# Layer 2's edge network computed during layer 0, and layer 0 summed tile by tile

**Trace summary.** One profiled execution on the slowest core, in us unless ns is written; L12 is line 12 of the kernel. 1 busy time (PEld: TensorE's weight loads), 2 busy tenths in 40 slices (PEclk: granted clock), 3 DMA queues, 4 the chain that ended last, 5 costly groups with the idle time before them and its releaser, 6 DMA issues.

```text
span 2801.0 us, 48575 instructions
## 1 busy us (share of the span) xinstructions
PE 2432.5 (87%) x9372; PEld 1405.3 (50%) x9372; DVE 1993.5 (71%) x5444; ACT 1288.9 (46%) x3445; POOL 1464.5 (52%) x1459
## 2 busy tenths in 40 slices
PE   1977728888759999989987999999999995999987
PEld 1566612222236666544445777777777782333333
DVE  6599924444499999932125999999999975666647
ACT  1588800000056565531336777777777770111105
POOL 4777777777576666610021333333333315777742
PEclk9999969999979999999997999999999997999999
DMA  8422257777767777720003544444444415777761
GB/s 309 114 64 62 61 179 210 208 208 209 169 192 217 217 216 216 202 40 0 0 9 106 136 121 133 128 125 128 128 132 123 132 60 185 205 206 206 207 130 60
DMA packets 213287, 402.83 MB, mean 144 GB/s; under 512 B 99056, under 2 KB 100720, under 8 KB 213104
## 3 DMA queue, kind: packets, MB, share of 16 engines
q0 software_dynamic: 100352, 312.57, 39.9%
q1 hardware_dynamic: 107104, 79.54, 10.0%
q10 hardware_dynamic: 5776, 10.11, 1.0%
HBM read 337.74 MB, written 43.25 MB: 136 GB/s over the span
## 4 chain that ended last, share of the span: by engine, by line
PE 57%; DMA 11%; DVE 8%; issue 5%; DVEq 2%; ACT 2%; POOL 1%; SPq 0%; POOLq 0%; ACTq 0%
PE bank L1019 12%; PE bank L1224 9%; PE bank L1226 7%; DMA gath<-projected,idx 5%; DMA gath<-nodes,idx 4%; PE bank L1111 4%; PE bank L1098 4%; PE bank L1079 4%; PE bank L1196 2%; PE bank L1197 2%; PE bank L1184 2%; PE bank L1228 2%; DVE msg L1526 2%; PE bank L1053 2%; PE bank L1286 1%
## 5 line engine op out<-in xcount | busy, mean ns | idle before, releaser
L454 POOL DMA_INDIRECT gath<-nodes,idx x864 | 848.0, 981 | 727.7 <-issue 216.6
L1019 PE MATMUL bank<-gath,small 128*128 128x512 f32 x576 | 312.4, 639 | 104.5 <-DMA gath<-projected,idx 84.3
L809 ACT ACTIVATE scaled<-wbuf,slot 128x128 f32<-128x128 f32 x1152 | 364.4, 387 | 0.0
L1452 DVE TENSOR_TENSOR acc<-acc,bank 128x512 f32 x288 | 196.8, 683 | 217.0 <-PE bank L1019 216.7
L1019 PE MATMUL bank<-gath,wbuf 128*128 128x512 f32 x576 | 294.7, 619 | 49.7 <-DVE wbuf L1431 25.9
L441 POOL DMA_INDIRECT slots_by_dst<-stage_d,drow x256 | 271.3, 1060 | 115.2 <-issue 76.1
L454 POOL DMA_INDIRECT gath<-projected,idx x288 | 274.0, 951 | 88.9 <-PE bank L1019 56.6
L1226 PEld LDWEIGHTS bank<-prod,scaled 128*128 128x128 f32 x1728 | 238.1, 191 | 138.2 <-issue 138.2
L1224 PE MATMUL bank<-prod,scaled 128*128 128x512 f32 x576 | 294.5, 593 | 0.0
L1019 PEld LDWEIGHTS bank<-gath,small 128*128 128x128 f32 x576 | 88.6, 190 | 327.6 <-issue 231.2
L1226 PE MATMUL bank<-prod,scaled 128*128 128x128 f32 x1728 | 239.2, 275 | 0.0
(11 more groups left out here) (231 smaller groups left out, 4689.4 us busy)
## 6 DMA issues: line engine op xcount, KB each, us to landing
gath<-nodes,idx POOLq DMA_INDIRECT x864, 3.6
slots_by_dst<-pad_d SPq DMA_DIRECT2D x1, 11520.0 KB, 35.1
acc<-slots_by_dst SPq DMA_DIRECT2D x36, 320.0 KB, 3.1
last_parts<-last_hi SPq DMA_DIRECT2D x72, 128.0 KB
last_parts<-last_lo SPq DMA_DIRECT2D x72, 128.0 KB
stage_d<-in_edge_attr SPq DMA_DIRECT2D x32, 256.0 KB
nodes<-gath SPq DMA_DIRECT2D x32, 256.0 KB, 2.0
gath<-projected,idx POOLq DMA_INDIRECT x288, 3.7
```

Source lines behind the costliest of these rows:

```text
L454: pool.indirect_dma_start(gath[k][:, :], None, source, bass.IndirectOffsetOnAxis(ap=idx[:, h, k:k + 1], axis=0))\
L809: nc.scalar.activation(scaled[j % 4][:, m, :], oh2[:, k, :], ACT.Copy, scale=y[:, m:m + 1])\
L1019: nc.tensor.matmul(bank[j // 2 % 4][:, :], oh[:, k, :], gath[k][:, :], start=j % 2 == 0, stop=j % 2 == 1)\
L1452: v.tensor_tensor(at, at, bank[j // 2 % 4][:, :], ALU.add).then_inc(sem(f"L{L}_acc"), 1)
```

**Old kernel.**

- median of 3: 2809.38 us
- the profiled execution: 2803.46 us, span 2801.0 us
- busy: TensorE, VectorE, ScalarE, GpSimd: 87%, 71%, 46%, 52%
- mean granted TensorE clock: 0.963 of full speed
- layer 0's gathers: 393 to 755 us of the span, 288 of them
- layer 2's edges: about 1514 to 2266 us
- DMA: 402.83 MB, mean 144 GB/s

**Task.**

```python
# layer 0: project, weigh, sum by destination (row = src, col = dst)
h = einsum('nf,ef->ne', x, weight); out = segment_sum(vals[:, None] * h[col], row, 2048)
# layer 1: messages with edge features, then a two-layer network on the nodes
msg = relu(x[src] + edge_attr_64 @ W_e + b_e); aggr = segment_sum(msg, dst, 2048)
# layer 2: an edge network, independent of x, gives the weights of the products
h = edge_attr_8                                   # 8 -> 64 -> 64 -> 64
for W in (W_mlp1, W_mlp2, W_mlp3): h = SILU_2MOM * silu(h @ W / sqrt(W.shape[0]))
w1, w2, w3, w4 = split(h @ W_mlp4 / sqrt(64), 4)  # 4 x 128
m0 = concat([w1*s0*y0, w4*einsum('eum,em->eu', s1, y1)/sqrt(3)]); m1 = concat([w2*s0 (x) y1, w3*s1*y0])
o0, o1 = lin_irreps(segment_sum(m0, dst), segment_sum(m1, dst))
# layer 3: mean over neighbours
h = x @ W_self.T + (segment_sum(x[src], dst) / deg) @ W_neigh.T + bias; out = layernorm(h) * gamma + beta
```

**Modification.** The three inner layers of the edge network, for 34 of the 36 halves, run in layer 0's loop: each half's slots are loaded again from DRAM, turned, sent through the layers, split, and the two parts stored to DRAM (four transfers of 128 KB); layer 2 loads them with one transfer a half. The last two halves are computed ahead of layer 2's loop. Layer 0's own slots (sorted by source) are now padded to 128 instead of 256, which makes 272 tiles, each with its own bank and its own accumulation. In every fourth tile of layer 0 ScalarE writes the weighted high part and VectorE the remainder, and two single-pass matmuls replace the fp32 one.

```diff
@@ -36,7 +36,11 @@
 PADS = ST - ET
 TURNS = ST // U
 ETURNS = ET // U
-G_ALL = 16 * ST // H8
+ST0 = E // P + NT
+TURNS0 = ST0 // U
+HALVES = ST // H8
+HALVES0 = 2 * TURNS0
+G_BASE = {0: 0, 1: 16 * ST0 // H8, 2: 16 * (ST0 + ST) // H8, 3: 16 * (ST0 + 2 * ST) // H8}
...
+
+            def load_chunk(H, h):
+                wait(sp, sem("mlp_ef"), H - 1)
+                gate(sp)
+                sp.dma_start(chunk[:, h], slots_d_v[:, bass.ds(H * H8, H8), :]).then_inc(sem(f"chunk{h}"), 16)
+
+            def store_hidden(H):
+                sp.wait_ge(sem("mlp_low"), H + 1)
+                gate(sp)
+                for e in range(2):
+                    for r, part in enumerate((last_hi, last_lo)):
+                        sp.dma_start(hidden_d[bass.ds(H, 1), 64 * r:64 * r + 64, e, :], part[64 * e:64 * e + 64, :].bitcast(F32))\
+                            .then_inc(sem("mlp_st"), 16)
+
+            load_chunk(0, 0)
+            load_chunk(1, 1)
+
+            def hidden0(i):
+                for h in range(2):
+                    if not isinstance(i, int) or i < TURNS0 - 1:
+                        load_chunk(i * 2 + h + 2, h)
+                    store_hidden(i * 2 + h)
+
+            turns(sp, TURNS0, hidden0)
+            sp.wait_ge(sem("mlp_ef"), HALVES0)
...
             def stack2(i):
                 for h in range(2):
                     H = i * 2 + h
-                    sp.wait_ge(sem("L2_low"), H + 1)
-                    gate(sp)
-
                     wait(sp, sem("L2_w"), (H - 1) * H8)
                     gate(sp)
-                    for e in range(2):
-                        for r, part in enumerate((last_hi, last_lo)):
-                            sp.dma_start(last_parts[h][e][64 * r:64 * r + 64, :].bitcast(F32),
-                                         part[64 * e:64 * e + 64, :].bitcast(F32))\
-                                .then_inc(sem(f"L2_stack{h}"), 16)
-
-            turns(sp, TURNS, stack2)
+                    sp.dma_start(last_parts[h][:, :, :].bitcast(F32), hidden_d[bass.ds(H, 1), :, :, :])\
+                        .then_inc(sem(f"L2_stack{h}"), 16)
+
+            sp.wait_ge(sem("mlp_st"), 64 * HALVES0)
+            stack2(0)
+            for H in range(HALVES0, HALVES):
+                store_hidden(H)
+            sp.wait_ge(sem("mlp_st"), 64 * HALVES)
+            with sp.Fori(1, TURNS - 1) as i:
+                stack2(i)
+            stack2(TURNS - 1)
...
+            act.wait_ge(sem("s_m0"), 1)
+            mlp_weights(load, early, "s_w")
+
+            def dense_ef(i, hh):
+                at_h = ahead(i, hh, 2, TURNS0)
+                if at_h is None:
+                    return
+                turn, h, H = at_h
+                act.wait_ge(sem(f"chunk{h}"), turn * 16 + 16)
+                wait(act, sem("mlp_tr"), H)
+                nc.scalar.activation(ef_rows.rearrange("p (t c) -> p t c", t=H8), chunk[:, h, :, EA:ROW], ACT.Copy)\
+                    .then_inc(sem("mlp_ef"), 1)
+
+            def turned_ef(of, H):
+                act.wait_ge(sem("mlp_tr"), H + 1)
+                wait(act, sem("mlp_z"), H * 3 - 2)
+                nc.scalar.activation(of.efT, bank[7][:, 0:P], ACT.Copy).then_inc(sem("mlp_efT"), 1)
+
+            def hidden(of, H, k):
+                act.wait_ge(sem("mlp_z"), H * 3 + k + 1)
+                if k == 2:
+
+                    wait(act, sem("mlp_low"), H)
+                nc.scalar.activation((of.hid[0], of.hid[1], of.last)[k], bank[6][:, :], ACT.Silu, scale=C1 if k == 0 else C2)\
+                    .then_inc(sem("mlp_h"), 1)
+                if k == 2:
+
+                    wait(act, sem("mlp_st"), H * 64)
+                    act.wait_ge(sem("mlp_h"), H * 3 + 3)
+                    nc.scalar.activation(last_hi[:, :], of.last, ACT.Copy).then_inc(sem("mlp_high"), 1)
+
             act.wait_ge(sem("s_slots0"), 3)
 
-            def idx0(i):
+            def idx0(i, hh):
+                at_h = ahead(i, hh, 2, TURNS0)
+                if at_h is None:
+                    return
+                _, h, H = at_h
+
+                wait(act, sem("L0_seg"), (H - 1) * H8)
+                wait(act, sem("L0_oh"), (H - 1) * H8)
+                nc.scalar.activation(slot0[:, h], slots0[:, bass.ds(H * H8, H8), :], ACT.Copy)
+                nc.scalar.activation(idx[:, h], slots0[:, bass.ds(H * H8, H8), 0], ACT.Copy).then_inc(sem("L0_idx"), 1)
+
+            idx0(0, 0)
+            idx0(0, 1)
+            dense_ef(0, 0)
+
+            def high0(i, h, k):
+
+                act.wait_ge(sem(f"gath{k}"), i * 32 + 16 * h + 16)
+                wait(act, sem("L0_seg"), i * U + h * H8 + k - 3)
+                nc.scalar.activation(msg_hi[:, :], gath[k][:, :], ACT.Copy, scale=slot0[:, h, k, 2:3]).then_inc(sem("L0_high"), 1)
+
+            def edges0(i):
                 for h in range(2):
                     H = i * 2 + h
-
-                    wait(act, sem("L0_seg"), (H - 1) * H8)
-                    wait(act, sem("L0_oh"), (H - 1) * H8)
-                    nc.scalar.activation(slot0[:, h], slots0[:, bass.ds(H * H8, H8), :], ACT.Copy)
-                    nc.scalar.activation(idx[:, h], slots0[:, bass.ds(H * H8, H8), 0], ACT.Copy).then_inc(sem("L0_idx"), 1)
-
-            turns(act, TURNS, idx0)
+                    turned_ef(early, H)
+                    dense_ef(i, h + 1)
+                    hidden(early, H, 0)
+                    high0(i, h, 3)
+                    hidden(early, H, 1)
+                    hidden(early, H, 2)
+                    high0(i, h, 7)
+                    idx0(i, h + 2)
+
+            turns(act, TURNS0, edges0)
 
             def root(L, n, s):
...
-            def attributes2(i, hh):
...
-            def turned2(i, hh):
...
-            def hidden2(i, hh, k):
...
-            attributes2(0, 0)
             slots2(0, 0)
-            turned2(0, 0)
-            for k in range(3):
-                hidden2(0, 0, k)
-            attributes2(0, 1)
-            turned2(0, 1)
-            hidden2(0, 1, 0)
-            hidden2(0, 1, 1)
+            for H in range(HALVES0, HALVES):
+                turned_ef(late, H)
+                for k in range(3):
+                    hidden(late, H, k)
...
                 for j in range(U):
                     if j % H8 == 0:
                         slots2(i, j // H8 + 1)
-                    if j % H8 == 1:
-                        attributes2(i, j // H8 + 2)
-                        hidden2(i, j // H8 + 1, 2)
-                    if j % H8 == 3:
-                        turned2(i, j // H8 + 2)
-                    if j % H8 in (5, 7):
-                        hidden2(i, j // H8 + 2, j % H8 // 2 - 2)
                     scaled2(i, j + 3)
...
+
+            def turn_ef(H, rows):
+                wait(pe, sem("mlp_efT"), H)
+                nc.tensor.transpose(bank[7][:, 0:P], rows, ident[:, :]).then_inc(sem("mlp_tr"), 1)
+
+            def layer(of, H, k):
+
+                wait(pe, sem("mlp_h"), H * 3 + k)
+                if k == 0:
+                    pe.wait_ge(sem("mlp_efT"), H + 1)
+                    for j in range(4):
+                        ins = nc.tensor.matmul(bank[6][:, P * j:P * j + P], of.m1[:, j, :], of.efT, start=True, stop=True)
+                else:
+                    ins = nc.tensor.matmul(bank[6][:, :], (of.m2, of.m3)[k - 1], of.hid[k - 1], start=True, stop=True)
+                ins.then_inc(sem("mlp_z"), 1)
+
+            def mlp0(i, j):
+                h, k = divmod(j, H8)
+                if k == 0:
+                    pe.wait_ge(sem("mlp_ef"), i * 2 + h + 1)
+                    turn_ef(i * 2 + h, ef_rows)
+                if k in (1, 3, 5):
+                    layer(early, i * 2 + h, k // 2)
 
                         pe.wait_ge(sem(f"L{L}_oh"), T + 1)
-                        pe.wait_ge(sem(f"gath{k}"), L * G_ALL + i * 32 + 16 * h + 16)
+                        pe.wait_ge(sem(f"gath{k}"), G_BASE[L] + i * 32 + 16 * h + 16)
+                        if L == 0:
+                            wait(pe, sem("L0_acc"), T - 3)
+                            if k % 4 == 3:
+                                pe.wait_ge(sem("L0_rest"), i * 4 + j // 4 + 1)
+                                nc.tensor.matmul(bank[j % 4][:, :], oh1_r[k // 4][:, :], msg_hi[:, :], start=True, stop=False)
+                                nc.tensor.matmul(bank[j % 4][:, :], oh1_r[k // 4][:, :], msg_lo[:, :], start=False, stop=True)\
+                                    .then_inc(sem("L0_seg"), 1)
+                                continue
+                            nc.tensor.matmul(bank[j % 4][:, :], oh[:, k, :], gath[k][:, :], start=True, stop=True)\
+                                .then_inc(sem("L0_seg"), 1)
+                            continue
                         if j % 2 == 0:
 
                             wait(pe, sem(f"L{L}_acc"), i * 8 + j // 2 - 3)
...
-                turns(pe, TURNS, body, first=2 if L == 3 else 1)
-
-            sums(0, oh0)
```

(121 more changed lines are left out.)

144 lines of the change are left out of this document (44 added, 100 removed).

**Effect.** The kernel now needs 1.1% less time.

The changed kernel takes 2777.52 us (median of 4 runs, 2777.16 to 2780.17) against 2808.45 us of the kernel before in the same comparison: 30.9 us less, a ratio of 0.9893 with a 95% interval of 0.9876 to 0.991. The forecast was 2745 us, so the time lies inside the forecast's range of 2718 to 2785 us, but the gain is less than half of the 64 us forecast. The two profiled executions (2803.46 and 2780.17 us) differ by less, 23.3 us; their spans are 2801.0 and 2778.3 us.

What follows compares the result with a forecast made beforehand. The prediction took VectorE to bound layer 2 once TensorE was relieved, and layer 0 to run at 1.3 us a tile; 2809 - 60 - 6 gave about 2743 us, stated as 2745 us, range 2718 to 2785.

Steps and rivals of the forecast that it cites:

- What made the kernel faster: Layer 2: without the network VectorE limits at 2.31 to 2.37 us a tile; 288 tiles save 50 to 70 us.
- the size of layer 0: Layer 0's gathers: 1.3 us a tile, 272 tiles in 354 us against 360, a gain of 6 us.
- the prediction's own sum: Whole kernel: 2809 - 60 - 6, about 2743 us, while the stated forecast was 2745 us.
- VectorE's load: Layer 0: an accumulation in each tile and the remainders take VectorE from 0.6 to about 1.2 us a tile.
- The risk: Layer 0: the chain network, high part, remainder through ScalarE before each eighth tile can stall TensorE.
- its way to a slower kernel: Layer 0 stalled to 1.55 us a tile (plus 62), layer 2 at 2.4 (less 43): 2828 us; chance of slower 0.06.
- give some back: Layer 0: single-pass pairs return some of the network's added 0.33 us of TensorE a tile; amount not stated.
- GpSimd's pace: Layer 0: GpSimd sets the pace before the change, 56 gathers in 70 us, 1.25 us a tile.
- the 16 gathers saved: Layer 0: 16 tiles fewer, which is 20 us.
- layer 0 bears the network's TensorE work: Layer 0: the network adds about 0.33 us of TensorE a tile; layer 3 shows that such a load fits.
- The two halves that stay late stand where two halves already stood: Ahead of layer 2's loop: the two late halves take the place of two already there before the loop.
- DMA traffic: Layer 0: stores and chunk loads join a DMA share of 0.71; no time was given for it.

**Why the prediction was wrong.**

**What made the kernel faster was named and sized rightly.** TensorE was full in layer 2. With the network's three layers gone from it, the loop of 288 tiles fell from 728.7 to 668.9 us, 59.8 us less against a forecast of 60 (2.31 to 2.37 us a tile forecast, 2.32 measured). Taking the network out of the kernel before, with layer 0 untouched, gives the same loop, 669.2 us. VectorE became the limit: two of its tiles take 4.62 us, and in 140 us it waited for no other engine, while TensorE waited four times for its products.

**What failed is the size of layer 0, "I take 1.3 us a tile: 272 tiles in 354 us against 360, a gain of 6 us".** It ran at 1.41 us a tile: 383.4 us of gathers, 21.8 us more than before. About 5 us more came behind the last gather, a term that the prediction did not have; without the network in layer 0 that stretch was 40.3 us, near the 41.1 of before, instead of 46.2. Against the forecast of 6 us less that is 27.8 and 5.1 us, together 32.9 us; 32.5 us lie between the forecast of 2745 us and the result (the prediction's own sum gives 2743). The other stretches are 10.2 us longer in the profiled execution of after than in that of before, of which 2.8 us stand ahead of layer 2's first tile. Most of the rest is of the size by which executions differ where their code does not. The kernel before started its gathers at 393.2 us, and with only layer 2 changed at 394.8. Behind layer 2 the changed kernel took 539.1 us, and with only the pairs taken out, the code there the same, 534.8.

**The cause is the two single-pass matmuls of every fourth tile.** For each such tile ScalarE writes the high part of the weighted rows, VectorE the remainder, and TensorE multiplies both. With these tiles summed in fp32 like the others, and all else as changed, the kernel takes 2737.9 us and its 272 gathers 344.1 us, 1.27 us each: the pairs cost 39.6 us. They make TensorE wait for a remainder that VectorE makes only after the accumulation of an earlier tile: 0.86, 1.10, 0.24 and 1.10 us in a turn of 16 tiles, 3.3 of 22.35 us, and TensorE waited for nothing else. These waits come on top of TensorE's 1.19 us of work a tile, network included, and so pass GpSimd's 1.25 us. VectorE's load was not what the prediction had wrong: it forecast about 1.2 us a tile, and 56.2 us in 51 gathers is 1.10. The Trainium skill, "PSUM — Partial Sum Buffer", section "Engine vs sequencer instructions", calls VectorE's queue strictly first in, first out and says that matmuls start in program order. This trace agrees: TensorE is through tile 6 at 607.26 us and starts nothing until the pair of tile 7 at 608.36.

**The risk was seen, but left out of the sum and put on the wrong engine.** The prediction feared a stall in front of each eighth tile, from the chain of the network's last layer, the high parts and the remainder through ScalarE, and used it only for its way to a slower kernel. The tiles were mostly right: 2.20 of the 3.30 us of a turn stand in front of each eighth tile. The engine was not. With ScalarE's order turned round, so that this chain no longer precedes tile 7's high part, the regular waits stayed at 1.10 us. Only the rare ones of 1.26 to 2.10 us went, seven in 350 us, in which ScalarE had waited for a store to DRAM; the gathers took 5 us less and the kernel 11 (2766.2 us). With VectorE's remainder moved ahead of the accumulation too, 2747.0 us: the same work in another order, 30.5 us faster. The step that should have been done was to lay VectorE's queue beside TensorE's. When VectorE starts to accumulate tile 5, at 606.70 us, it needs 1.6 us until the remainder is made (608.31), and TensorE has only the rest of tile 6 to do, until 607.26.

**That the single-pass pairs "give some back" was true of TensorE's work and harmful to the time.** With the pairs TensorE was busy for 58.7 us in 51 gathers, 1.15 us a tile, where all in fp32 takes 67.9 us in 56, 1.21. But with the network and all tiles in fp32 the gathers ran at 1.27 us, and GpSimd's own pace is 1.25 us: there was next to nothing to relieve. The Trainium skill, "FP8 and Floating Point Precision", section "TensorE Precision Notes", gives true fp32 four passes; by that an estimate for two single passes is half of 0.86 us, 0.43 us. In the trace the pair held TensorE for 0.56 us (603.10 to 603.66), more than that, and the measured time decides: a pair saves 0.30 us.

**The rest.** GpSimd's pace, the 16 gathers saved, and that layer 0 bears the network's TensorE work were right in themselves: the network moved alone, all of it, with 288 tiles in fp32 and one accumulation a pair of tiles, gives 2749.1 us, 58.6 us less than before. "The two halves that stay late stand where two halves already stood" held nearly: from the first gather of layer 2 to its first tile it took 24.1 us against 21.3 before. But it hid that this stretch falls to 10.1 us when all 36 halves are moved. So the change is three parts, each measured on top of the one before: the network moved, -58.6 us; padding to 128 with one accumulation a tile and two late halves, -11.2 us; the pairs, +39.6 us. Their sum must come out near the -30.9 us measured, as each part starts where the one before it ends, so it is no check of them. Nor are the parts independent: without the network, the gathers with pairs took 351.9 us, by an estimate only 12 us more than 272 at 1.25 us.

**What to carry to other kernels.**

Before work is taken off an engine, ask whether that engine sets the pace in that stage: here the relief of TensorE in layer 0 replaced work that fitted under the gathers by a wait that did not. Where one engine makes an operand for another, look at what stands ahead of it in the maker's queue, above all the accumulations that wait for the consumer, and count how much the consumer has to do meanwhile. And run the parts of a change alone: here the move, the padding and the accumulation of every tile are worth 69 us without the pairs, where the whole change gave 31.

**What was not expected of the hardware.**

The pairs' waits are not a matter of TensorE's load: without the network TensorE was busy for 45.9 of 70 us in layer 0 and still waited 1.41, 1.41, 2.83 and 1.45 us in front of its pairs, with VectorE at 60.1 of 70 us and gathers at 1.30 us. DMA traffic was no obstacle where it had been suspected: the share in layer 0 rose from 0.71 to 0.88 in the kernel with all fp32, moving 289 GB/s instead of 208, and gathers still went out every 1.25 us in that stretch and every 1.27 us in the whole layer.
